# A two-layer vision tower: the second layer's experts with stationary weights and pairs of tiles

## What was changed

`experts(1, ...)` gives way to a function of its own, `experts1`. The gate and up weights are stationary in blocks of 128 x 128, and the turned tokens of two tiles (222 columns) move; the hidden values come out turned already, so that the four transposes of hidden rows fall away with their copy. The four down products of a tile stay apart, in two PSUM banks, and VectorE multiplies each with its routing weight as it adds it. The first two terms of the result move from GpSimd to VectorE, the ReLU from VectorE to ScalarE, and GpSimd's taps treat both halves of the features in one instruction. All loops are written out; there are six pairs, the last of one tile.

```diff
+        def experts1(begin):
...
+            n, PW = NT, 2 * W
+            take = area(0, CHOICE)
+            xT = [take(128, 2 * PW) for _ in range(2)]
+            sg = take(128, E1 * PW)
+            hid = [take(128, E1 * PW) for _ in range(2)]
+            take = area(CHOICE + 8 * NT * E)
+            yv = [take(W, D) for _ in range(2)]
+            rl = [take(W, D) for _ in range(2)]
+            conv_acc = [take(128, 2 * W) for _ in range(2)]
+            conv_tmp = take(128, 2 * W)
...
+            xb, cb, gb, ub, yb = bank[0], bank[1], bank[2:4], bank[4:6], bank[6:8]
+            pairs = [tuple(range(t, min(t + 2, n))) for t in range(0, n, 2)]
+            x = lambda t: scr[:, t * SCR:t * SCR + D]
+            wgt = lambda t, e: cw[:, t, e:e + 1]
+            ADDS = 3 + E1
+            @part("tensor")
+            def _(pe):
+                begin(pe)
+                def turn(p):
+                    if p >= 1:
+                        pe.wait_ge(te, p)
+                    for j, t in enumerate(pairs[p]):
+                        for c in range(2):
+                            mm = T.transpose(xb[:, c * PW + j * W:c * PW + (j + 1) * W],
+                                             x(t)[:, c * 128:(c + 1) * 128], ident_sb[0:W, 0:W])
+                    mm.then_inc(td, 1)
+                def wide(p, b_, o, freed, done):
+                    m = len(pairs[p]) * W
+                    for g in range(2):
+                        if p >= 1:
+                            pe.wait_ge(freed, 2 * p - 1 + g)
+                        for e in (2 * g, 2 * g + 1):
+                            for c in range(2):
+                                w0 = c * 2 * FF + o + e * I1
+                                mm = T.matmul(b_[g][:, (e % 2) * PW:(e % 2) * PW + m], w_gu[:, 0, w0:w0 + I1],
+                                              xT[p % 2][:, c * PW:c * PW + m], start=c == 0, stop=c == 1)
+                        mm.then_inc(done, 1)
+                def down_(t):
+                    p, j = t // 2, t % 2
+                    pe.wait_ge(cvd, t + 1)
+                    if t >= 1:
+                        pe.wait_ge(step, ADDS * (t - 1) + 3)
+                    for c in range(2):
+                        mm = T.transpose(cb[0:W, c * 128:(c + 1) * 128], conv_acc[t % 2][:, c * W:(c + 1) * W],
+                                         ident_sb[:, :])
+                    mm.then_inc(cvt, 1)
+                    pe.wait_ge(hd, 2 * p + 2)
+                    for g in range(2):
+                        if t >= 1:
+                            pe.wait_ge(step, ADDS * (t - 1) + 3 + 2 * g + 2)
+                        for e in (2 * g, 2 * g + 1):
+                            mm = T.matmul(yb[g][0:W, (e % 2) * D:(e % 2 + 1) * D],
+                                          hid[p % 2][:, e * PW + j * W:e * PW + (j + 1) * W],
+                                          w_dn[:, 0, e * D:(e + 1) * D], start=True, stop=True)
+                        mm.then_inc(md, 1)
+                turn(0)
+                for p in range(len(pairs)):
+                    pe.wait_ge(te, p + 1)
+                    wide(p, gb, 0, sd, gd)
+                    if p >= 1:
+                        down_(pairs[p - 1][0])
+                    wide(p, ub, FF, hd, ud)
+                    if p + 1 < len(pairs):
+                        turn(p + 1)
+                    if p >= 1:
+                        down_(pairs[p - 1][1])
+                for t in pairs[-1]:
+                    down_(t)
+            def turned(act, p):
+                act.wait_ge(td, p + 1)
+                m = len(pairs[p]) * W
+                if p >= 2:
+                    act.wait_ge(ud, 2 * p - 2)
+                    act.wait_ge(cvd, 2 * p - 2)
+                A.activation(xT[p % 2].rearrange("p (c w) -> p c w", c=2)[:, :, 0:m],
+                             xb[:, 0:2 * PW].rearrange("p (c w) -> p c w", c=2)[:, :, 0:m],
+                             ACT.Copy).then_inc(te, 1)
+            @first_rows.append
+            def _(act):
+                begin(act)
+                turned(act, 0)
+            @part("scalar")
+            def _(act):
+                def tap(t):
+                    act.wait_ge(te, t // 2 + 1)
+                    if t >= 2:
+                        act.wait_ge(cvt, t - 1)
+                    for c in range(2):
+                        x0 = c * PW + (t % 2) * W
+                        ins = A.activation(conv_acc[t % 2][:, c * W:(c + 1) * W], xT[t // 2 % 2][:, x0:x0 + W],
+                                           ACT.Identity, bias=conv_sb[:, c, KC:KC + 1],
+                                           scale=conv_sb[:, c, KC - 1:KC])
+                    ins.then_inc(cv0, 1)
+                def relu(t):
+                    if t >= 2:
+                        act.wait_ge(step, ADDS * (t - 2) + 2)
+                    A.activation(rl[t % 2], x(t), ACT.Relu, scale=wgt(t, E1 + 3)).then_inc(rls, 1)
+                act.wait_ge(routed1, 1)
+                for p, tiles in enumerate(pairs):
+                    m = len(tiles) * W
+                    for t in tiles:
+                        tap(t)
+                    for g in range(2):
+                        act.wait_ge(gd, 2 * p + g + 1)
+                        if p >= 1:
+                            act.wait_ge(hd, 2 * p)
+                        A.activation(sg[:, g * 2 * PW:(g + 1) * 2 * PW].rearrange("p (e w) -> p e w", e=2)[:, :, 0:m],
+                                     gb[g][:, 0:2 * PW].rearrange("p (e w) -> p e w", e=2)[:, :, 0:m],
+                                     ACT.Silu).then_inc(sd, 1)
+                    if p + 1 < len(pairs):
+                        turned(act, p + 1)
+                    for t in tiles:
+                        relu(t)
+            @part("vector")
+            def _(dve):
+                begin(dve)
+                dve.wait_ge(routed1, 1)
+                def gated(p):
+                    m = len(pairs[p]) * W
+                    if p >= 2:
+                        dve.wait_ge(md, 2 * (pairs[p - 2][-1] + 1))
+                    for g in range(2):
+                        dve.wait_ge(ud, 2 * p + g + 1)
+                        dve.wait_ge(sd, 2 * p + g + 1)
+                        v = lambda a: a.rearrange("p (e w) -> p e w", e=2)[:, :, 0:m]
+                        V.tensor_tensor(v(hid[p % 2][:, g * 2 * PW:(g + 1) * 2 * PW]),
+                                        v(sg[:, g * 2 * PW:(g + 1) * 2 * PW]),
+                                        v(ub[g][:, 0:2 * PW]), ALU.mult).then_inc(hd, 1)
+                def result(t):
+                    y, k = yv[t % 2], ADDS * t
+                    if t >= 2:
+                        dve.wait_ge(ys[t % 2], 16 * (t // 2))
+                    V.scalar_tensor_tensor(y, x(t), skipw[:, t:t + 1], hs(t), ALU.mult, ALU.add).then_inc(step, 1)
+                    dve.wait_ge(step, k + 1)
+                    dve.wait_ge(rls, t + 1)
+                    V.tensor_tensor(y, y, rl[t % 2], ALU.add).then_inc(step, 1)
+                    dve.wait_ge(step, k + 2)
+                    dve.wait_ge(cvt, t + 1)
+                    V.tensor_tensor(y, y, cb[0:W, 0:D], ALU.add).then_inc(step, 1)
+                    for e in range(E1):
+                        dve.wait_ge(step, k + 3 + e)
+                        dve.wait_ge(md, 2 * t + e // 2 + 1)
+                        ins = V.scalar_tensor_tensor(y, yb[e // 2][0:W, (e % 2) * D:(e % 2 + 1) * D], wgt(t, e), y,
+                                                     ALU.mult, ALU.add)
+                        ins.then_inc(step, 1)
+                    dve.wait_ge(step, k + ADDS)
+                    dve.sem_inc(yd)
+                for p in range(len(pairs)):
+                    if p >= 1:
+                        result(pairs[p - 1][0])
+                    gated(p)
+                    if p >= 1:
+                        result(pairs[p - 1][1])
+                for t in pairs[-1]:
+                    result(t)
+            @part("gpsimd")
+            def _(pool):
+                begin(pool)
+                tap = lambda j: conv_sb[:, :, KC - 1 - j:KC - j].unsqueeze(3).broadcast_to([128, 2, G, Q - j])
+                m4 = conv_tmp.rearrange("p (c b q) -> p c b q", c=2, b=G)
+                for t in range(n):
+                    x4 = xT[t // 2 % 2].rearrange("p (c j b q) -> p c j b q", c=2, j=2, b=G)[:, :, t % 2, :, :]
+                    a4 = conv_acc[t % 2].rearrange("p (c b q) -> p c b q", c=2, b=G)
+                    pool.wait_ge(cv0, t + 1)
+                    for j in range(1, KC):
+                        k = (KC - 1) * 2 * t + 2 * j - 1
+                        if t + j > 1:
+                            pool.wait_ge(cvs, k - 1)
+                        P.tensor_tensor(m4[:, :, :, 0:Q - j], x4[:, :, :, 0:Q - j], tap(j), ALU.mult).then_inc(cvs, 1)
+                        pool.wait_ge(cvs, k)
```

(24 more changed lines are left out.)

## The program it belongs to

```python
def _L1_ffn_ref(hidden_states, Wr, router_bias, Wg, Wu, Wd, conv_w, conv_b):   # x: tokens x 256
    scores = jax.nn.sigmoid(x @ Wr)
    _, idx = lax.top_k(scores + router_bias, 2)
    w = jnp.take_along_axis(scores, idx, axis=-1)
    w = w / (jnp.sum(w, axis=-1, keepdims=True) + 1e-09)
    cw = jnp.zeros((T, 8), dtype=x.dtype).at[jnp.arange(T)[:, None], idx].add(w)
    g = jnp.einsum('th,ehi->tei', x, Wg)          # 4 experts, 256 -> 128
    u = jnp.einsum('th,ehi->tei', x, Wu)
    hid = jax.nn.silu(g) * u
    mlp_out = jnp.einsum('tei,eih->teh', hid, Wd) # 128 -> 256
    routed = jnp.einsum('te,teh->th', cw[:, :4], mlp_out)
    routed = routed + cw[:, 4:5] * x + cw[:, 6:7] * x + cw[:, 7:8] * jax.nn.relu(x)
    shared = lax.conv_general_dilated(...)        # depthwise, causal, 4 taps, per image
    return routed + shared
...
h = h + _L1_ffn_ref(_layernorm(h), ...)
```

## Baseline

| | |
|---|---|
| Median of three runs | 613.29 us (608.26 to 615.40) |
| The profiled execution's own time | 615.40 us, span in the trace 614.4 us |
| Busy, whole span | TensorE 522.6 (85%), VectorE 325.5 (53%), ScalarE 223.9 (36%), GpSimd 309.0 (50%) |
| 549.8 to 605.2 us (expert stage of layer two, 55.4 us): busy | TensorE 55.4, VectorE 25.1, ScalarE 23.5, GpSimd 48.3 us |
| TensorE's granted clock | 0.78 of full in 540.0 to 549.8, 1.00 in 549.8 to 605.2 |
| Last operation of routing on VectorE ends | 547.25 us |
| Last addition on VectorE ends | 610.84 us, the last store is issued at 610.87 |

### One profiled run, no edit

One profiled execution on the slowest core, in us unless ns is written; L12 is line 12 of the kernel. 1 busy time (PEld: TensorE's weight loads), 2 busy tenths in 40 slices (PEclk: granted clock), 3 DMA queues, 4 the chain that ended last, 5 costly groups with the idle time before them and its releaser, 6 DMA issues.

```text
span 614.4 us, 10596 instructions
## 1 busy us (share of the span) xinstructions
PE 522.6 (85%) x2872; PEld 335.9 (55%) x2873; DVE 325.5 (53%) x930; ACT 223.9 (36%) x504; POOL 309.0 (50%) x525
## 2 busy tenths in 40 slices
PE   6599979989873189999999992767799899989996
PEld 4384434489753146666656652333344798735654
DVE  0136869957796712222222221688679676664443
ACT  0003456634652022232222320232467345754441
POOL 0016977757493213233233321366666565558885
PEclk9699979969995579999999997699789799979999
DMA  4369800000011311111111211241000000000000
GB/s 160 107 215 420 344 1 2 0 1 1 3 46 36 73 32 43 44 51 37 49 47 39 51 34 41 70 135 33 0 2 1 1 1 1 2 1 21 18 22 20
DMA packets 15571, 33.81 MB, mean 55 GB/s; under 512 B 4184, under 2 KB 9287, under 8 KB 14390
## 3 DMA queue, kind: packets, MB, share of 16 engines
q1 hardware_dynamic: 13046, 26.62, 12.3%
q0 software_dynamic: 2496, 6.85, 3.9%
HBM read 27.58 MB, written 5.88 MB: 54 GB/s over the span
## 4 chain that ended last, share of the span: by engine, by line
PE 63%; DVE 12%; issue 8%; POOL 7%; DMA 4%; SPq 3%; ACT 2%; DVEq 1%; POOLq 0%; ACTq 0%
PE psum L1504 20%; PE psum L1528 10%; PE psum L608 6%; PE psum L750 6%; PE psum L313 4%; PE psum L731 3%; PE psum L478 3%; PE psum L1513 3%; SPq L256 2%; DMA scr<-expert_outputs 2%; PE psum L833 2%; DVE work L572 2%; DVE work L553 2%; POOL rstd L408 2%; PE psum L1498 1%
## 5 line engine op out<-in xcount | busy, mean ns | idle before, releaser
L1504 PE MATMUL psum<-w_gu,work 128*128 (+1 forms) x296 | 144.5, 613 | 2.1 <-ACT work L1337 2.1
L1504 PEld LDWEIGHTS psum<-w_gu,work 128*128 128x128 f32 (+1 forms) x296 | 53.5, 192 | 45.9 <-issue 42.3
L1301 POOL DMA_INDIRECT expert_outputs<-work,dst_u x26 | 25.7, 987 | 95.1 <-DVE work L1405 55.7
L1528 PE MATMUL psum<-w_dn,work 128*128 (+1 forms) x296 | 70.1, 380 | 0.8 <-ACT work L1361 0.8
L1434 DVE SCALAR_TENSOR_TENSOR work<-psum,work 128x512 f32<-128x512 f32 x26 | 19.5, 751 | 87.6 <-PE psum L1504 87.6
L553 POOL TENSOR_TENSOR work<-work,headmask_sb 128x296 f32<-128x296 f32 x66 | 51.9, 814 | 23.3 <-ACT work L523 23.3
L478 PE MATMUL psum<-wqkv_sb,work 128*111 128x512 f32 (+1 forms) x176 | 62.8, 503 | 0.3 <-ACT work L437 0.3
L1361 ACT ACTIVATE work<-psum 128x512 f32<-128x512 f32 (+1 forms) x37 | 21.5, 581 | 106.7 <-PE psum L1513 106.7
L1528 PEld LDWEIGHTS psum<-w_dn,work 128*128 128x128 f32 (+1 forms) x296 | 52.3, 186 | 8.1 <-issue 1.5
L608 PE MATMUL psum<-work 128*37 128x296 f32 x264 | 54.2, 454 | 2.4 <-DVE work L553 2.3
L716 POOL TENSOR_TENSOR work<-v_all,imgmask_sb 111x256 f32<-111x256 f32 x66 | 38.5, 612 | 21.6 <-PE psum L750 21.6
(11 more groups left out here) (168 smaller groups left out, 941.6 us busy)
## 6 DMA issues: line engine op xcount, KB each, us to landing
w_gu<-gate_up SPq DMA_DIRECT2D x9, 1024.0 KB, 16.1
w_dn<-down SPq DMA_DIRECT2D x9, 512.0 KB, 17.2
w_gu<-patches SPq DMA_DIRECT2D x11, 333.0 KB, 3.0
scr<-expert_outputs SPq DMA_DIRECT2D x10, 222.0 KB
wqkv_sb<-wqkv SPq DMA_DIRECT2D x2, 768.0 KB, 5.9
expert_inputs<-scr SPq DMA_DIRECT2D x11, 111.0 KB
out<-work SPq DMA_DIRECT2D x10, 111.0 KB
w_gu<-tok_w SPq DMA_DIRECT2D x2, 384.0 KB, 4.1
```

What stands on the lines that cost most here:

```text
L1301: pool.indirect_dma_start(ys_d[:, :], bass.IndirectOffsetOnAxis(dst_u[:, i:i + 1], 0), yv[s], None).then_inc(ys[s], 16)
L1504: mm = T.matmul(b_[0:R, :], xT[s][:, c * R:(c + 1) * R], gu[:, ds(e * (4 * FF) + c * 2 * FF + o, FF)], start=c == 0, stop=c == 1)
L1528: mm = T.matmul(yb[0:R, 0:D], hT[:, c * R:(c + 1) * R], dn[:, ds(e * (4 * D) + c * D, D)], start=c == 0, stop=c == 3)
```

## A guess before measuring

It took TensorE as the limit before, then ScalarE's wait (10.8 us periods) and VectorE at the end: 547.25 to 550.3, four periods to 593.5, plus 14.6, 608.1 against 610.84; one us of the 2.7 given back. Predicted 611.5 us, range 606.5 to 617.

## On the chip

About level: a run takes 0.48% more time than it did.

Twenty executions of each kernel: 615.27 us median after the change (610.65 to 619.11) against 612.67 us before (607.19 to 617.69). The ratio is 1.0048 with a 95% interval of 1.0025 to 1.0072: slower, by about 3 us.

The account below looks back on a forecast made before the run.

Parts of the forecast that it names:

- the likeliest case: Whole kernel: time within 1% of the kernel before, chance 0.69; faster by over 1% had 0.18, slower 0.13.
- TensorE's products: Second layer's expert stage: eight products of 222 columns take 2.98 us, gate and up 5.96 a pair instead of 6.88.
- The wait for ScalarE in each period: Each pair: next gate waits 2.3 us for taps, SiLUs and copy, against 1.73 of down products; period about 10.8 us.
- The start: After routing ends at 547.25: four taps, two SiLUs and the copy bring the second pair's gate to 550.3.
- The end: After 593.5 VectorE takes over: four results of 3.5 us, seven dependent operations each, plus last gating, 14.6 us in all.
- The sum: Routing end 547.25, second gate 550.3, last gate 593.5 after four periods, end 608.1 against 610.84 before: 2.7 us less.
- the microsecond for the clock: One us of the forecast gain given back for a colder TensorE clock after its wait for routing.
- strongest counter-case: VectorE's results at 3.8 us and ScalarE's wait 1.5 us a pair more: about 620 us; slower by over 1%, 0.13.

## Looking back

### Why the prediction was wrong

It forecast 611.5 us, about 2 us less than before; the kernel became about 3 us slower. The direction was wrong. The range, 606.5 to 617, and the likeliest case, within 1% either way, held the time only because both are wide beside the stage: all its misses, 6.45 us, went one way.

**The main cause.** The change does take work from TensorE, 1.6 us a pair (11.9 us before; 10.28 with nothing else in the way). It gives back more than that, because it hangs TensorE on ScalarE's and VectorE's work at three places. Counted from the first gate product to the end, the stage takes 74.63 us before and 77.71 after. With four convolution accumulators instead of two, so that ScalarE's taps don't wait for TensorE to turn the pair before, it takes 71.82: that wait is the largest loss, 5.9 us, and the main cause. With VectorE adding two of the four down products it takes 72.93 (4.8 us less), and with ScalarE waiting for the routing later, 74.31 (3.4 us less). The first or the second, taken away alone, brings the stage clearly below the 74.63 us of before; the third brings it level. With the first and the third taken away together it is 68.35.

**TensorE's products: right.** The prediction priced eight products of 222 columns at 2.98 us; they took 3.01. A weight block of 128 x 128 for so few columns costs nothing visible here.

**The wait for ScalarE in each period: right in kind, too small.** The prediction saw that the next gate waits for taps, SiLUs and copy behind the turn of the accumulators, and put the period at 10.8 us. It was 11.21. The wait itself was right, 2.27 us from the turn to the gate where 2.3 were forecast; but the gate behind a wait takes 3.27 instead of 3.0 us, and the down products 1.83 instead of 1.73. Over the three periods after the second pair's own (11.21, 11.22 and 10.84) that is 0.9 us. What the prediction didn't see is that the wait could be had back: it is set by the number of accumulators and not by ScalarE's amount of work.

**The start: this step failed.** The prediction put the second pair's gate 3.05 us behind the end of routing. It came 4.40 us behind it, because the table load for SiLU (1.28 us) now stands behind the wait for routing, where before it ran while VectorE routed. The trace of before showed that load, and the sum left it out. Then that gate ran at a mean of 0.66 of full clock and took 4.95 us, which makes the second pair's period 12.79 instead of 10.8: 2.0 us, where the prediction gave back one. With the wait for routing moved behind the first SiLUs the gate came 1.70 us earlier and took 3.27 us at full clock, so load, wait and clock hang together; what each of the three is worth alone was not measured.

**The end: right in kind, too small.** The prediction put four results of 3.5 us and a gating in a row, 14.6 us. It was 16.8. The results took about 3.9, 4.2, 3.5 and 3.7 us, 1.2 more than forecast: the first two of their seven operations stretch while GpSimd works on the convolution, and a TensorE at a low clock (3.65 us for the last down products instead of 1.73) held the last result up by 0.27. Half a microsecond more passes before the first of them starts, since VectorE still gates the fifth pair when the last gate begins. With two of the four additions left out the stretch behind the last gate is 4.5 us shorter.

**The sum.** From the end of routing to the end of the span: 67.15 us before, 64.4 forecast (before the microsecond for the clock), 70.88 measured. The misses are 1.35 at the start, 2.0 and 0.9 in the periods and 2.2 at the end, 6.45 us together. (Counted so, the change costs 3.73 us, 0.65 more than from the first gate product: routing takes 6.83 us from there instead of 7.48, for GpSimd has nothing to do beside it as long as ScalarE waits.)

The prediction's strongest counter-case named two of the right places. It put VectorE's results at 3.8 us, which is what they took on average, and ScalarE's wait at 1.5 us a pair more, where it was 0.4; its 620 us are a little more than its own figures add up to (four results and four periods make 618.7). The table load wasn't in it.

### What to carry to other kernels

When work is taken from the engine that sets the time, write down for each buffer which engine frees it and what that engine does next: one buffer pair too few put ScalarE's whole turn on TensorE's path and cost 5.9 us, nearly twice the 3.1 us by which the stage became longer. A wait moved to the front of an engine's program holds back everything behind it, a table load included, and can cost the TensorE clock as well. A last tile has no next tile to hide behind, so count the dependent operations that remain after the last product.

### What the runs showed of the hardware

TensorE's clock fell after a short wait. In the first pair's products it was granted 0.56 up to 539.5 and 1.00 from there on, through a wait of 2.35 us behind four transposes. It fell as the second pair's gate began: 0.50 of 2.4 GHz from 546.2 to 549.0, and 1.00 again from 549.5, a mean of 0.66 over the gate's 4.95 us. The two other kernels with such a wait (2.31 and 2.35 us) show the same 4.95 us. Where ScalarE waited for the routing only ahead of its first ReLU, TensorE's wait was 0.63 us and the clock stayed at 1.00 in the gate, though the first pair's products had begun at the low clock there too (0.55). The last down products fell to 0.54 likewise, behind 3.70 us in which TensorE was busy for 1.94.

VectorE's operations with two tensors in SBUF can stretch beside a working GpSimd: in the changed kernel the same 111x256 addition took 0.42 us with GpSimd idle and 0.65 to 0.74 us beside its convolution, and the first term 0.48 us with GpSimd idle and 0.48 to 0.95 beside it. The additions that read one tensor from PSUM took 0.42 us in both cases. The Trainium skill's page "SBUF — State Buffer", section "SBUF: two separate sides", says that a VectorE operation with two SBUF inputs and a GpSimd operation that reads SBUF exclude one another on a shared port; this trace agrees, with 0.74 against 0.42 us. VectorE's routing shows it at a larger scale: 6.83 us from the first gate product to its end without GpSimd, 8.36 beside its convolution.

A table load cost its own 1.28 us and no more: the last tap ended at 542.85, the load began at 542.87, and the SiLU began at 544.16. The Trainium skill's page "ScalarE: Activation LUTs", section "What ACT_TABLE_LOAD costs", adds a drain of about 1.38 us to each switch; the trace doesn't agree, with 0.02 us ahead of the load and 0.01 behind it.
